# Attention: the weighted sums of two key blocks issued together, over a ring of four blocks of probabilities

### What does this kernel compute?

```python
q = x @ Wq + bq; k = x @ Wk + bk; v = x @ Wv + bv      # 8 x 512 x 128
q, k, v = (t.reshape(B * NUM_HEAD, -1, 8) for t in (q, k, v))
attn = jax.nn.softmax(jnp.einsum('bqd,bkd->bqk', q, k) * SCALE, axis=-1)
ctx = jnp.einsum('bqk,bkd->bqd', attn, v).reshape(B, S, D)
ctx = layer_norm(ctx + x) @ Wf + bf
```

### Which lines change?

`probs` gets four slots in place of two, and an exponential waits for the weighted sum four blocks back. The weighted sums of key blocks 0 and 1 of a tile are issued together in block 2, and those of blocks 2 and 3 in block 0 of the next tile, at the place in the block where single ones stood.

```diff
+PROBS = 4
...
-        probs = sb("a_probs", [P, 2, NG, 512])
+        probs = sb("a_probs", [P, PROBS, NG, 512])
...
-                        if g == 0 and not (s.first() and 4 * tau + kt < 2):
-
-                            act.wait_ge(pv_done, s.at(16, 4 * tau + kt - 1))
-                        act.activation(probs[:, kt % 2, g, :], score[:, g % 2, :], ACT.Exp,
+                        if g == 0 and not (s.first() and 4 * tau + kt < PROBS):
+
+                            act.wait_ge(pv_done, s.at(16, 4 * tau + kt - PROBS + 1))
+                        act.activation(probs[:, kt % PROBS, g, :], score[:, g % 2, :], ACT.Exp,
...
-                                   probs[:, kt % 2, g, :], start=(kt == 0), stop=(kt == KT - 1),
+                                   probs[:, kt % PROBS, g, :], start=(kt == 0), stop=(kt == KT - 1),
...
+            def weighted_pair(s, tau, kt, half):
+                for k in (kt, kt + 1):
+                    weighted(s, tau, k, half)
...
-                    if kt:
-                        weighted(s, tau, kt - 1, s.p)
-                    elif tau:
-                        weighted(s, tau - 1, KT - 1, s.p)
-                    elif not s.first():
-                        weighted(Stage(s.i, 0) if s.p else Stage(s.i - 1, 1), TILES - 1, KT - 1, 1 - s.p)
+                    if kt == 2:
+                        weighted_pair(s, tau, 0, s.p)
+                    elif kt == 0 and tau:
+                        weighted_pair(s, tau - 1, 2, s.p)
+                    elif kt == 0 and not s.first():
+                        weighted_pair(Stage(s.i, 0) if s.p else Stage(s.i - 1, 1), TILES - 1, 2, 1 - s.p)
...
-            weighted(last, TILES - 1, KT - 1, 1)
+            weighted_pair(last, TILES - 1, 2, 1)
```

### What did one profiled run look like?

One profiled execution on the slowest core, in us unless ns is written; L12 is line 12 of the kernel. 1 busy time (PEld: TensorE's weight loads), 2 busy tenths in 40 slices (PEclk: granted clock), 3 DMA queues, 4 the chain that ended last, 5 costly groups with the idle time before them and its releaser, 6 DMA issues. The chain is left out here.

```text
span 1141.0 us, 18343 instructions
## 1 busy us (share of the span) xinstructions
PE 995.5 (87%) x5032; PEld 421.4 (37%) x5032; DVE 846.0 (74%) x1678; ACT 769.5 (67%) x1460; POOL 643.6 (56%) x781
## 2 busy tenths in 40 slices
PE   4699999998999999869999999999999977878860
PEld 3133333332333322123444444444444334545430
DVE  4598888897989898748776777777677785565555
ACT  1077777776777777657777877787887646666651
POOL 6444536353545423346668778786977640655555
PEclk9999999999999999879999999999999987999985
DMA  2553935132322311669868777776776325112126
GB/s 59 94 97 97 202 87 115 44 57 52 47 61 37 70 20 46 180 186 254 225 178 234 203 200 193 227 215 179 219 210 198 91 105 192 54 51 84 55 96 238
DMA packets 102379, 149.78 MB, mean 131 GB/s; under 512 B 18216, under 2 KB 72088, under 8 KB 101838
## 3 DMA queue, kind: packets, MB, share of 16 engines
q1 hardware_dynamic: 95470, 139.65, 46.0%
q0 software_dynamic: 6272, 8.94, 2.6%
q10 hardware_dynamic: 544, 0.13, 0.2%
HBM read 109.44 MB, written 40.04 MB: 131 GB/s over the span
## 5 line engine op out<-in xcount | busy, mean ns | idle before, releaser
L809 ACT ACTIVATE a_probs<-a_score 128x512 f32<-128x512 f32 x512 | 291.9, 598 | 118.9 <-PE a_score L890 111.8
L985 DVE TENSOR_REDUCE a_mx<-a_mxps 128x2 f32<-128x1024 f32 x256 | 306.5, 1211 | 51.1 <-PE a_mxps L881 46.4
L1583 POOL TENSOR_TENSOR m_hidl<-m_hid,m_hidh 128x512 f16<-128x512 f32 x203 | 234.2, 1169 | 84.7 <-ACT m_hidh L1646 78.0
L1652 ACT ACTIVATE m_h<-m_h 128x512 f32<-128x512 f32 (+1 forms) x264 | 153.4, 581 | 60.3 <-PE m_h L1760 54.2
L1855 DVE TENSOR_TENSOR m_hid<-m_h,p_gates 128x512 f32<-128x512 f32 x196 | 134.0, 688 | 68.1 <-ACT m_h L1652 63.2
L902 PE MATMUL a_ops<-a_probs,a_vst 128*32 128x512 f32 x1024 | 138.4, 613 | 0.5 <-ACT a_probs L809 0.5
L1646 ACT ACTIVATE m_hidh<-m_hid 128x512 f16<-128x512 f32 x203 | 126.1, 621 | 13.2 <-DVE m_hid L1855 12.9
L2150 POOL DMA_INDIRECT t_picked<-e_yrow,p_rows x77 | 76.7, 996 | 84.4 <-DVE e_yrow L2285 59.7
L1738 PE MATMUL m_y<-m_hidh,p_wdh 128*128 128x512 f16 (+1 forms) x264 | 100.4, 380 | 21.3 <-POOL m_hidl L1583 19.7
L890 PE MATMUL a_score<-a_qstack,a_kstack 128*128 128x512 f16 x256 | 98.1, 389 | 6.4 <-ACT a_probs L809 3.3
L2298 DVE SCALAR_TENSOR_TENSOR e_hidl<-e_h,e_hidh 128x468 f16<-128x468 f32 (+1 forms) x96 | 57.4, 603 | 62.2 <-ACT e_hidh L2166 51.4
(11 more groups left out here) (293 smaller groups left out, 1915.6 us busy)
## 6 DMA issues: line engine op xcount, KB each, us to landing
p_gates<-t_cw SPq DMA_DIRECT2D x256, 256.0 KB
t_slots<-p_blank SPq DMA_DIRECT2D x8, 723.9 KB
p_rows<-t_slots SPq DMA_DIRECT2D x7, 723.9 KB
t_qparts<-a_qparts SPq DMA_DIRECT2D x32, 128.0 KB
t_picked<-p_blank SPq DMA_DIRECT2D x8, 512.0 KB
p_raw<-up SPq DMA_DIRECT2D x8, 512.0 KB, 5.5
p_raw<-down SPq DMA_DIRECT2D x8, 512.0 KB, 5.5
a_xin<-x SPq DMA_DIRECT2D x8, 256.0 KB, 5.0
```

Of the source, the lines that this page charges most:

```text
L809: act.activation(probs[:, kt % 2, g, :], score[:, g % 2, :], ACT.Exp, scale=SCALE / (QS * QS)).then_inc(exp_done, 1)
L985: dve.tensor_reduce(mx[ahead % 2][:, j // 2, g:g + 2], mxps[:, j % 2, :, :], AX.X, ALU.max).then_inc(mx_done, 1)
L1583: pool.tensor_tensor(hidl[0:r0, k % r, :], hid[0:r0, k % r, :], hidh[0:r0, k % r, :], ALU.subtract).then_inc(lo_done[0], 1)
L1652: act.activation(h, h, ACT.Silu, scale=1.0 / WS).then_inc(silu_done, 1)
```

### How long did it take before?

| | |
|---|---|
| median of 3 runs | 1145.13 us (1142.84 to 1145.99) |
| profiled execution, its own time | 1142.7 us |
| its span | 1141.0 us |
| TensorE busy (matmuls) | 995.5 us, 87% |
| VectorE busy | 846.0 us, 74% |
| ScalarE busy | 769.5 us, 67% |
| GpSimd busy | 643.6 us, 56% |
| weighted sums, L902 | 138.4 us busy, x1024, from 60.5 to about 490 us |
| exponentials, L809 | 291.9 us busy, x512, 598 ns each |
| reductions of the maxima, L985 | 306.5 us busy, x256, 1211 ns each |

### What was predicted before the run?

TensorE was taken to set the pace in attention, with score banks freed at ScalarE's pace after the change. A 32 us loss less 15 us of saved switches made 17 us, from 1145 to about 1161 us, range 1138 to 1180.

### Faster or slower?

Run time went up by 1.5%.

The kernel with the change takes 1161.43 us (1160.51 to 1163.48, 4 runs) against 1144.14 us (4 runs) for the one before on the same chip: ratio 1.0147, interval 1.0124 to 1.017. It is 17 us slower.

The account below looks back on a forecast made before the run.

Parts of the forecast that it names:

- Each switch between full matmuls and a weighted sum costs 0.24 us, so 64 pairs save 15 us.: On TensorE in attention: each switch in and out costs some 0.24 us; halving the switches saves 64 x 0.24 = 15 us.
- Scores have two banks and follow ScalarE's pace after the change: Eight scores between pairs: each waits for the exponential two before; the eighth starts at 3.8 us, against 3.3 for TensorE alone.
- today a weighted sum stands after every four scores, and that gives ScalarE time: In the kernel before, a weighted sum after every four scores was taken to give ScalarE time for its exponentials.
- The sum's check, 6.7 us for two blocks: TensorE's two key blocks: sixteen matmuls at about 0.22 us, two weighted sums and some 1.06 us of fills take 6.7 us.
- The size, 0.5 us lost per pair: Waits for score banks in attention, with fills considered, were taken as 0.5 us per pair: 64 x 0.5 = 32 us.
- Fills bring ScalarE a copy too: Fills in the stretch of scores delay TensorE but mostly bring ScalarE a copy too; part of the 0.5 us per pair.
- VectorE hides behind ScalarE or adds a little: VectorE's reductions, with two banks of their own, are squeezed alike but come out slightly earlier, so they hide or add little.
- 64 equal pairs, and beyond attention nothing changes: Saving and loss were each multiplied by 64 pairs, 15 and 32 us; outside attention no change in time was expected.

### Why the total was right and where its parts were not

The main cause: the change takes TensorE's own work, a weighted sum, out from between groups of four scores, and there it had been covering waits. With it gone, TensorE waits for PSUM banks that ScalarE holds, and that costs more than the saved switches bring. A sequence from the regular middle shows it. Set against the distance at which the same two instructions follow each other when nothing holds them, TensorE's matmuls that waited for ScalarE started 1.8 us late in all before the change and 4.8 us late after it, and those that waited for VectorE 0.1 and 0.3 us late. That is 3.2 us more; eight pairs save 1.8 us, and the sequence took 54.80 us against 53.36.

Four couples of kernels, each with single sums and with pairs, test it. From the first weighted sums to the last the pair cost 15.0 us as it is. With exponentials of half the columns it cost 14.9, with reductions of half the elements 12.7, and with both, so that all banks come free early, 4.1. In the medians of the whole kernel these are 17.3, 18.6, 13.3 and 7.5 us. So some 10 us of the loss are these banks. With short exponentials alone VectorE took over as the limit: in the same sequence the waits for it rose to 1.7 us. With short reductions alone the waits for ScalarE stayed at 4.8 us. With only the ring of four and single sums the time was 1143.36 us, as before. More score banks, which would test the cause directly, were not tried.

- **Each switch between full matmuls and a weighted sum costs 0.24 us, so 64 pairs save 15 us.** Right. From the start of a single sum to the next score it was 1.00 us, from the start of a pair to the next score 1.86 us, and from a score to the sum or pair it stayed at 0.31 us against 0.22 between full matmuls: 2 x 1.00 - 1.86 + 0.09 = 0.23 us saved per pair, 14.7 us in all. The Trainium skill, "TensorEngine Tiling (Array Packing)", Key Properties, says that changing the tiling mode drains TensorE. The trace agrees: a sum that follows another in the same mode costs 0.86 us, one with a switch in and out 1.09. The same page of the Trainium skill, PSUM Bottleneck, warns that after a fourfold speedup of TensorE by tiling, copying out of PSUM may become the bottleneck. Here TensorE gained by fewer switches and far less, but the bottleneck was of that kind: the waits for banks cost more than the 14.7 us.

- **Scores have two banks and follow ScalarE's pace after the change, while "today a weighted sum stands after every four scores, and that gives ScalarE time".** The first half is right: after 1.38 us of idleness eight exponentials ran one after the other, and two scores in a row took up to 0.88 us in place of 0.60. Its sizes were a little low: the eight took 4.62 us and the last 0.60 of it, so their starts lay 0.57 us apart, not 0.55, and the eighth score started 4.04 us after the first, not 3.8. The second half failed. The kernel before waited too, 0.21 us in each key block without a fill (two scores in 0.81 us). So in the three stretches of two key blocks with the smallest fills or none, and in the one with the values and router logits, the change lost only 0.03 to 0.06 us net, not the 0.5 - 0.24 = 0.26 us of the sum. Shortening the exponentials of the kernel before gained 10 us, which shows the wait that the sum left out. The sum's check, 6.7 us for two blocks from parts without a wait, had hidden it in an average taken over blocks with fills.

- **The size, 0.5 us lost per pair.** Too high. A regular sequence lost 1.44 us net, or (1.44 + 8 x 0.23) / 8 = 0.41 us gross per pair. It is spread unevenly: 0.26 to 0.29 in those four stretches, 0.75 beside the key projection.

- **Fills bring ScalarE a copy too.** Right in direction, but not the mechanism of the largest loss. ScalarE does not only copy: it stands 1.34 us, in order, for VectorE's transpose of the key projection, with two finished scores behind it. The weighted sum that stood there kept TensorE going (a wait of 0.18 us); without it the wait is 1.17 us. Neither shortening took it away: with both, the stretch took 7.78 us with the pair against 7.04 with single sums.

- **VectorE hides behind ScalarE or adds a little.** Right for the change as it is: short reductions cut the loss from 17 to 13 us, in a regular sequence from 1.44 to 1.13 us, nearly all of that in the stretch with the transposed tokens. But it lies close behind; with short exponentials it became the limit at once.

- **64 equal pairs, and beyond attention nothing changes.** The first part failed. At 1.44 us a sequence the 63 stretches would have lost 11.3 us, and they lost 15.0. Of the 3.6 us more, 2.4 lie in the third sequence and 1.0 in the first two. In the second and third, the maxima of the next tile, sent through memory, arrived later against the scores that need them: the first score of the second tile waited 1.70 us in place of 0.75, and 1.82 in place of 0.93. In the third, before and then after:

```profile
180.57 0.39 PE L890 MATMUL a_score<-p_gates,p_raw 128*128 128x512 f16 x1 [0.93 <-DMA p_gates<-a_mT]
```

```profile
185.05 0.39 PE L891 MATMUL a_score<-p_gates,p_raw 128*128 128x512 f16 x1 [1.82 <-DMA p_gates<-a_mT]
```

Right after this wait the granted clock read 0.50 from 186 to 188 us (third figure from the end of the first row), 1.2 in place of 2.4 GHz, and the pair took 2.97 us in place of 1.92:

```profile
186.00:188.00 2.00, 2.00 (x10) 0.40 (x12) 1.39 (x4) 0.74 (x2) 0.00 (x0) 0.50 1.12 139
186.60 2.97 PE L903 MATMUL a_ops<-a_probs,a_vst 128*32 128x512 f32 x16
```

In the kernel before, the clock read 1.00 there. So of the 2.4 us some 0.9 are the longer wait and the rest the slower clock behind it. Whether the clock falls there in every run is not known, as one execution was profiled.

Of the second part too little is known. From the start of the last sum, or pair, the kernel took 2.8 us longer to its end. Some 0.8 us are the second sum of the last pair: the first matmul of the experts came 12.2 us after the pair's start, 11.4 after the single sum's. The other 2.0 us lie in code that the change does not touch. The five kernels with single sums took 651.8 to 654.1 us from there to the end, so these 2.0 us cannot be told from chance.

So that 1161 us was met by the measured 1161.43 us was luck: two errors cancelled. The regular loss was put too high (0.5 in place of 0.41 us gross per pair, 32 in place of 26 us), and some 6 us outside the regular pattern were left out, 3.6 in attention and 2.8 behind its last pair. What share the late transfers, the last sequence and the tail would have in them by themselves was not tried.

### What carries over to other kernels?

A matmul group between two bursts of work that share PSUM banks is also the time in which other engines empty those banks; before grouping such work to save its fixed cost, count for each burst what the emptying engine needs against what TensorE needs, and read the waits of the kernel before in stretches without fills, not in an average. A deeper ring behind the limit buys nothing. A fill whose result passes through a second engine and is taken in order by the one that frees the banks does least harm ahead of a piece of TensorE work that needs no bank from it: beside the key projection TensorE waited 0.18 us with such a piece and 1.17 without. Moving the fill was not tried.

### What did the runs show that was not expected?

Two limits can stand so close behind each other that removing either leaves most of the loss: 18.6 us with short exponentials and 13.3 us with short reductions, but 7.5 us with both, against 17.3 us with neither. And an exponential of 256 columns took 382 ns against 597 ns for 512, so half the columns saved only 215 ns; a reduction over half the elements took 688 ns against 1206 ns.
